# Gated cumulative layer and two local-attention layers on eight cores: ScalarE takes the first four sigmoids of a chunk before the squares of the previous one

### What is the reference?

```python
qkv = einsum('bsd,ed->bse', x, W_qkv) + b_qkv
q, k, v = split(qkv, 3)
kv_state = cumsum(k * v, axis=1)
g = sigmoid(einsum('bsd,ed->bse', x, W_gate) + b_gate)
x = layernorm(x + q * kv_state * g)
# then two layers of local attention and a gated FFN, a residual and a last layernorm
```

### Which lines change?

In stage A ScalarE's order is altered at the three borders between chunks. Before: two squares of chunk c-1, eight sigmoids of chunk c. After: sigmoids 0 to 3 of chunk c, the two squares of chunk c-1, sigmoids 4 to 7 of chunk c. The squares of the last chunk stay at the end. No wait and no instruction of another engine is altered.

```diff
-        for c in range(CH):
-            for e in range(8):
+        def gates(c, e0):
+            for e in range(e0, e0 + 4):
                 n = 8 * c + e
                 se.wait_ge(s["p_g"], n + 1)
                 if c > 0:
                     se.wait_ge(s["v_s"], 2 * c - 1 + e // 4)
                 se.activation(m.g[:, N * e:N * (e + 1)], bank(e % 4), AF.Sigmoid,
                               bias=col(e)).then_inc(s["a_g"], 1)
+
+        for c in range(CH):
+            gates(c, 0)
+            if c > 0:
+                square(c - 1, 0)
+                square(c - 1, 1)
+            gates(c, 4)
             for e in range(8):
...
-            square(c, 0)
-            square(c, 1)
+        square(3, 0)
+        square(3, 1)
```

### Where does the old version spend its time?

How to read it: one execution, slowest core, us unless ns; L and a number is a source line. 1 busy time by engine, 2 the same in 40 slices (tenths; PEclk the granted TensorE clock), 3 DMA queues, 4 the chain that set the end, 5 groups by cost and what they waited for, 6 DMA issues and landing times.

```text
span 1907.7 us, 26853 instructions; the slowest of 8 cores (1900.0 to 1907.7 us)
## 1 busy us (share of the span) xinstructions
PE 1697.6 (89%) x8048; PEld 768.9 (40%) x8208; DVE 862.8 (45%) x1256; ACT 697.7 (37%) x1092; POOL 338.2 (18%) x471
## 2 busy tenths in 40 slices
PE   6999986799876999999999878998679999999995
PEld 2444432344432444444444333444234444444442
DVE  1474455778854231222322167788442343333423
ACT  1223224777762211202111167777512232221311
POOL 7000023333310101101010333333011010010100
PEclk9999997999988999999999999999789999999998
DMA  9930019000002947929474360000069188393841
GB/s 154 167 72 14 9 41 158 12 12 9 5 1 39 154 68 104 165 45 161 79 113 81 66 111 2 12 13 2 1 114 175 18 136 166 62 162 81 149 77 44
DMA packets 49735, 145.68 MB, mean 76 GB/s; under 512 B 5312, under 2 KB 13760, under 8 KB 48832
## 3 DMA queue, kind: packets, MB, share of 16 engines
q0 software_dynamic: 37088, 122.70, 41.3%
q1 hardware_dynamic: 12512, 21.26, 3.6%
HBM read 254.04 MB, written 12.58 MB: 140 GB/s over the span
## 4 chain that ended last, share of the span: by engine, by line
PE 72%; DVE 11%; issue 7%; ACT 4%; DMA 3%; POOL 2%; DVEq 1%; ACTq 0%; POOLq 0%; another core or an unknown queue 0%
PE PS L512 27%; PE PS L532 14%; PE PS L271 6%; PE PS L316 5%; PE PS L342 3%; PE PS L255 3%; DMA RW<-w_i 2%; DVE mt L675 2%; PE PS L413 2%; PE PS L396 2%; POOL kE L1175 2%; PE PS L428 2%; PE PS L362 1%; PE PS L236 1%; PE PS L235 1%
## 5 line engine op out<-in xcount | busy, mean ns | idle before, releaser
L512 PE MATMUL PS<-HN,RW 128*128 128x512 bf16 x1975 | 437.8, 380 | 13.6 <-DVE HG L812 8.5
L812 DVE SCALAR_TENSOR_TENSOR HG<-PS,k_cols,gl 128x512 bf16<-128x512 f32 (+1 forms) x176 | 131.8, 750 | 449.6 <-ACT gl L1037 441.7
L532 PE MATMUL PS<-HG,RW 128*128 128x512 bf16 x1382 | 307.1, 379 | 6.1 <-DVE HG L812 4.1
L512 PEld LDWEIGHTS PS<-HN,RW 128*128 128x128 bf16 x2016 | 197.4, 98 | 252.7 <-issue 19.5
L1037 ACT ACTIVATE gl<-PS,k_cols 128x512 bf16<-128x512 f32 x168 | 115.4, 687 | 415.2 <-PE PS L512 415.0
L1068 POOL DMA_DIRECT2D RW<-w_i x168 | 89.5, 535 | 725.3 <-PE PS L512 670.5
L532 PEld LDWEIGHTS PS<-HG,RW 128*128 128x128 bf16 x1408 | 137.3, 98 | 171.9 <-issue 7.6
L946 ACT ACTIVATE PT<-PS 128x512 bf16<-128x512 f32 (+3 forms) x304 | 158.5, 561 | 89.8 <-PE PS L396 88.0
L271 PE MATMUL PS<-XT,RW 128*128 128x512 bf16 x752 | 165.6, 378 | 1.8 <-ACT gate L880 0.9
L512 PE MATMUL PS<-RQ,RW 128*128 128x512 bf16 x658 | 149.1, 387 | 17.5 <-DVE XT L741 16.5
L833 DVE SCALAR_TENSOR_TENSOR XT<-PS,k_cols,XT 128x512 bf16<-128x512 f32 x64 | 48.0, 751 | 210.6 <-PE PS L532 210.4
(11 more groups left out here) (119 smaller groups left out, 1789.8 us busy)
## 6 DMA issues: line engine op xcount, KB each, us to landing
RW<-w_i POOLq DMA_DIRECT2D x190, 512.0 KB, 10.0
out<-outf SPq DMA_DIRECT2D x32, 256.0 KB, 9.2
RW<-wa POOLq DMA_DIRECT2D x8, 768.0 KB, 41.0
rope<-crope SPq DMA_DIRECT2D x16, 256.0 KB, 2.9
x1h<-XT SPq DMA_DIRECT2D x4, 1024.0 KB, 4.8
x1l<-x1h SPq DMA_DIRECT2D x4, 1024.0 KB, 21.2
XT<-xT POOLq DMA_DIRECT2D x6, 512.0 KB, 64.7
RQ<-wqkv_i POOLq DMA_DIRECT2D x1, 3072.0 KB, 90.3
```

Of the source, the lines that this page charges most:

```text
L512: ins = pe.matmul(bank(bb + k), w[:, o:o + 128], hn(c, j), start=(j == 0), stop=(j == 7))
L532: ins = pe.matmul(bank(6 + e % 2), w2(b, e), m.HG[:, N * b:N * (b + 1)], start=(b == 0), stop=(b == NB - 1))
L812: ve.scalar_tensor_tensor(m.HG[0:p1, N * b:N * (b + 1)], bank(bb, 0, N, 0, p1), col(lay(l) + 16 + b, 0, p1), m.gl[n % 2][0:p1, :], op0=OP. ...
```

### How fast was the old version?

| quantity | value |
|---|---|
| time, median of 3 runs (lowest to highest) | 1909.81 us (1909.06 to 1910.76) |
| profiled execution: its time, span of the slowest core | 1909.51 us, 1907.7 us |
| spans of the eight cores | 1900.0 to 1907.7 us |
| TensorE busy (matmul) | 1697.6 us, 89% |
| VectorE, ScalarE, GpSimd busy | 45%, 37%, 18% |
| chain that ended last, by engine | TensorE 72%, VectorE 11%, issue 7%, ScalarE 4% |

### What did the forecast say?

TensorE was taken to bound stage A, standing still for ScalarE at chunk borders. Waits of 7.5 us plus slower products of 3.0 us gave 10.4 us, so 1909.8 - 10.4 = 1899.4 us; predicted 1899.5, range 1896.5 to 1904.5 us.

### What happened to the run time?

Change in run time: -0.57%.

| | before | after |
|---|---|---|
| time, median of 6 runs | 1909.63 us | 1899.07 us |
| ratio, 95% interval | | 0.9943 (0.9931 to 0.9954) |
| profiled execution: its time, span of the slowest core | 1909.51, 1907.7 us | 1899.11, 1897.5 us |
| mean span of the eight cores | 1904.5 us | 1893.8 us |
| first gate product of chunk 1 to the start of layer 1, mean of eight cores | 199.3 us | 188.5 us |

The kernel is 10.6 us faster at the median; the ratio is a gain of 0.57%. The last two rows are worked out from the traces: the start of layer 1 is the first memset that GpSimd makes once stage A's sums are done. All of the gain lies in stage A from its first border on (10.8 us, where 10.4 were forecast), and what follows takes as long as before.

The account below looks back on a forecast made before the run.

Parts of the forecast that it names:

- The waits, 7.5 us in the sum: Stage A, three chunk borders: TensorE's waits of 3.23, 3.02 and 1.21 us before the fifth gate product go, 7.5 us.
- The slower products, 3.0 us in the sum: Stage A, second and third border: four gate products return from 8.35 and 8.75 us to 7.07, saving 3.0 us.
- The first sigmoid needs only the first addition onto x, so the table load starts where the squares did: ScalarE, second border: load can start at 141.46 us, first sigmoid ends near 143.4, before its bank is wanted at 144.08.
- The squares and the last sigmoids are still in time: Stage A, second border: squares end near 148.9 us, before the column sums; last sigmoid near 152, so k doesn't wait.
- Everything behind moves forward by the same time: VectorE's work and the attention behind stage A move forward with TensorE's products, so the whole 10.4 us is gained.
- the time would be given back behind stage A: Behind stage A: slower products or loads no earlier return the gain, ending at 1908 to 1911 us; within 0.2%, chance 0.06.

### Why was the prediction right?

The forecast was 1899.5 us, and the measured median is 1899.07. The main cause of the gain is that TensorE no longer waits for the PSUM bank (the buffer into which it writes a product) that the first sigmoid of a chunk frees: before, it stood still for 1.2, 3.2 and 3.0 us at the three borders between chunks, and after, the eight gate products of each chunk run back to back in 14.0 us.

**The waits, 7.5 us in the sum.** Right. The decisive run left ScalarE's order as it was and gave the fifth and sixth gate product two other banks: the waits vanished, and that kernel took 1897.4 us against 1907.5 us for the kernel before on the same chip, the same ratio (0.9943) as the change. In the other direction, with the new order but TensorE held at two borders until the first square was done, the kernel took 1905.9 us, 8.5 us more than the one with two other banks. So the order of ScalarE matters only through TensorE's wait.

**The slower products, 3.0 us in the sum.** Right in cause, and right in size on average. They were slower because TensorE had just stood still: with 12 spare matmuls put into the idle time of the second and third border and nothing else changed, the four products behind took 7.07 or 7.08 us on all eight cores. The 3.0 us came from one core; over the eight cores of the trace before the loss was 0.0 to 5.9 us, 3.1 us on average. That the core read lay near the average was luck. The clock is what fell: on that core it was granted at 1.00 from 140 to 145 us and at 0.66 on average from 145 to 150 us, around the end of the second wait (144.08 to 147.31 us). At the full clock, 2.4 GHz, matmuls in a row start 0.22 us apart (64 in 14.0 us); at half, 1.2 GHz, it is 0.43 us (the loads of their weights behind the third wait, at 211.81, 212.23 and 212.66 us). The Trainium skill, page "TensorE: Matmul & The Clock Gate", section "What's actually happening", says that TensorE's clock is 1.2 GHz unless recent activity has released it to 2.4 GHz. The rows agree.

**The first sigmoid needs only the first addition onto x, so the table load starts where the squares did.** Right: forecast with a load at 141.46 us and four sigmoids ended near 145.2, measured 141.57 and 145.3.

**The squares and the last sigmoids are still in time.** Right: the squares ended at 148.9 us and the column sums started at 151.0; the last sigmoid ended at 152.0 and k started at 154.5. That the squares can't stand just anywhere was shown by putting them behind all eight sigmoids: the sums then waited 2.78 us at each border, and the kernel took 1908.2 us against 1907.5 us for the kernel before on that chip, nothing gained.

**Everything behind moves forward by the same time.** Right: from the start of layer 1 to the end the cores took 1628.0 us before and 1627.7 us after, on average. What was feared, that the time would be given back behind stage A, didn't happen.

### What carries over to other kernels?

When an engine in program order frees a buffer for the bottleneck engine and also does work that is wanted only later, put the freeing first, and then check the deadline of the work put off: here the squares had 2.1 us to spare in the middle, and none behind all eight sigmoids. Read the price of such a wait as the idle time plus the slower work behind it, which here was another 40% of the idle time (3.0 of 7.5 us), and read it on several cores, since it differs between them. More buffers can buy the same as a better order: two other banks brought the same 0.6%.

### What did the runs show of the hardware?

The same wait doesn't always cost the same. Before the change core 3 and core 2 both stood still for 3.2 us at the second border; the view by stretches (columns as above) for core 3

```profile
140.00:146.00 6.00, 3.58 (x17) 1.41 (x15) 1.95 (x2) 5.01 (x4) 0.00 (x0) 1.00 0.00 0
146.00:157.00 11.00, 10.18 (x34) 4.09 (x35) 0.00 (x0) 4.48 (x7) 0.00 (x0) 0.69 0.01 1
```

and for core 2

```profile
142.00:148.00 6.00, 3.20 (x15) 1.26 (x13) 1.61 (x2) 5.34 (x4) 0.00 (x0) 1.00 0.00 0
148.00:159.00 11.00, 10.46 (x48) 4.78 (x50) 0.00 (x0) 4.82 (x8) 0.00 (x0) 1.00 0.01 1
```

shows a granted clock of 0.69 in the 11 us from about the end of the wait on the one (34 matmuls done) and 1.00 on the other (48 done). Behind waits of 3.0 to 3.2 us (the kernel before) four products were slower in 13 of 16 cases, behind 2.9 to 3.2 us (TensorE held until the first square) in 11 of 16, behind 1.2 us in none of 8, and behind 0.4 to 0.6 us in none of 16. With the squares behind all eight sigmoids, column sums were slower behind 2.8 us in 7 of 24 cases.

A table load cost ScalarE 1.3 us in all, not more: before the change two squares ended at 145.17 us and the first sigmoid, with the load between, started at 146.48. The Trainium skill, page "ScalarE: Activation LUTs", section "What ACT_TABLE_LOAD costs", gives about 1283 ns for the load, which agrees with the row of 1.28 us, and adds about 1380 ns for a drain, which this trace does not show; the measurement decides.

One thing stays open. With the spare products the kernel gained 5.1 us, of which stage A explains 3. In a stretch of layer 1 the granted clock was 0.85 on all eight cores before, and with the spare products 0.93 on two cores, 0.88 on two and 0.85 on four; the view by stretches, core 0 before:

```profile
535.00:635.00 100.00, 74.77 (x332) 32.06 (x331) 40.90 (x61) 35.29 (x55) 8.24 (x13) 0.85 0.30 48
```

and core 7 with the spare products:

```profile
533.00:633.00 100.00, 73.04 (x359) 32.46 (x358) 42.19 (x63) 36.63 (x57) 9.28 (x15) 0.93 0.35 58
```

But the clock of this stretch was also 0.88 on one core of the kernel after and on two cores with two other banks. And from the start of layer 1 to the end (median of eight cores) the trace before took 1628.5 us and the one with spare products 1626.1, but those with two other banks and with the wait put back 1625.5 and 1625.4, without any spare products. The trace before also comes from the series in which that kernel took 2 us longer, and none of it was taken beside the experiments. So these rows don't show that the spare products brought the other 2 us, and why the clock there differs was not tested.
